# 16-head attention with q and k rows from padded weights in four 32-row strips, as fp32r parts

## The edit

q and k of a group of four heads are projected with weights padded so that each head has a strip of 32 rows: its 8 rows three times, then zeros. ScalarE rounds the projection to fp32r with a sign and a bias per row, VectorE adds the rest, and so a strip holds high and low parts as 24 rows; q and k differ in which part each row holds. Both score matmuls now read 24 or 26 rows of fp32r straight from there. Nothing goes through DRAM. A slot makes two 512-wide maxima blocks in neighbouring banks, and one instruction reduces both (1024 elements, 256 of them); two transposed blocks go with them, in an order of strips set by TURN. The negated maxima are added to q by TensorE (identity matmuls, two more rows per strip). Transposes, copies of v and output projections are taken four blocks at a time. The output projection of the second sequence ends this phase, where it was in the local phase before, and the local phase has a few more waits.

```diff
-SPLIT = 3
-QK_ROWS = SPLIT * SPLIT * DH0
-PAD_ROWS = -(-QK_ROWS // STRIP) * STRIP
-AUG = PAD_ROWS + SPLIT
-LEAD = 44
+QK_ROWS = 3 * DH0
+AUG = QK_ROWS + 2
...
-        bank = [ctx.enter_context(nc.psum_tensor(f"bank{i}", [P, BANK], F32)) for i in range(8)]
+        psum = ctx.enter_context(nc.psum_tensor("psum", [P, 8, BANK], F32))
+        bank = [psum[:, i, :] for i in range(8)]
...
-        UH, HALVES, QT = H0 // 2, SEQ // BANK, BANK // P
-        xT = rb("a_xT", [P, SEQ])
-        parts = [rb(f"a_parts{j}", [P, SPLIT, SEQ], BF16) for j in range(2)]
-        rest = rb("a_rest", [P, 2, BANK])
-        augq = [rb(f"a_augq{u}", [AUG, HALVES, UH, BANK], BF16) for u in range(2)]
-        augk = [rb(f"a_augk{u}", [AUG, UH, SEQ], BF16) for u in range(2)]
...
+        wqk = rb("a_wqk", [P, 2, NG, P])
+        aug = rb("a_aug", [P, 2, 3])
...
+        near = [rb(f"a_near{i}", [P, BANK], F32R) for i in range(2)]
+        rows = [[rb(f"a_rows{j}{i}", [P, SEQ], F32R) for i in range(3)] for j in range(2)]
+        shifted = [rb(f"a_shifted{i}", [P, BANK], F32R) for i in range(2)]
         vaug = [rb(f"a_v{b}", [P, TPB, H0, STRIP]) for b in range(NB)]
-        PROBS = 9
+        PROBS = 12
...
+        nmax = [rb(f"a_nmax{i}", [P, QT, GH, STRIP], F32R) for i in range(2)]
...
+        SLOTS = len(UNITS) * PER
+        LEAD, PVLAG, BEGIN = PER + 3, 3, -2
+        END = SLOTS + LEAD + 22
+        TURN = (2, 0, 3, 1)
+        soon, later = {}, {}
+
+        def at(table, slot, *use):
+            table.setdefault(slot, []).append(use)
+
+        for m in range(SLOTS):
+            at(later, m, "max", m)
+            for t in (2 * m, 2 * m + 1):
+                at(soon, m + LEAD, "s", t)
+        for G in range(NB * NG):
+            for i in range(4):
+                at(soon, PER * HALVES * (G - 1) + 4 + 7 * i if G else -1 + i // 3, "qk", G, i)
...
-                    mm(bank[m % 3][:, :], augq[au][0:PAD_ROWS, part, hu, qt * P:(qt + 1) * P],
-                       augk[au][0:PAD_ROWS, hu, half * BANK:(half + 1) * BANK], start=True,
-                       stop=True).then_inc(a_smax, 1)
...
-                    mm(bank[3 + t % 3][:, :], augk[au][:, hu, kt * P:(kt + 1) * P], augq[au][:, half, hu, :],
-                       start=True, stop=True).then_inc(a_sT, 1)
...
+            def score(t):
+                u, r = divmod(t, 2 * PER)
+                b, g, half = UNITS[u]
+                kt, hh = divmod(r, GH)
+                strip = slice(hh * STRIP, hh * STRIP + AUG)
+                out = open_soon(("s", t))
+                pe.wait_ge(a_act, sturn["shift", u] + 1)
+                mm(out, rows[1][u // 2 % 3][strip, kt * P:(kt + 1) * P], shifted[u % 2][strip, :], start=True,
+                   stop=True).then_inc(a_soon, 1)
...
+                    G, half = divmod(u, HALVES)
+                    qt, hh = r // GH, TURN[r % GH]
+                    strip = slice(hh * STRIP, hh * STRIP + QK_ROWS)
+                    out = open_later(("max", m))
+                    pe.wait_ge(a_qk, 4 * G + 3 + half)
+                    for i in range(HALVES):
+                        q0 = half * BANK + qt * P
+                        done = mm(out[i], rows[0][G % 3][strip, q0:q0 + P],
+                                  rows[1][G % 3][strip, i * BANK:(i + 1) * BANK], start=True, stop=True)
+                        if i:
+                            done.then_inc(a_later, 1)
+                        if pieces:
+                            score(pieces[i][1])
...
+                    elif kind == "qk":
+                        G, i = use[1:]
+                        j, half = 1 - i // 2, i % 2
+                        out = open_soon(use)
+                        pe.wait_ge(ld_wqk, 16 * 2)
+                        pe.wait_ge(a_act, sturn["x", G // NG, half] + 1)
+                        mm(out, wqk[:, j, G % NG, :], xT[G // NG][:, half * BANK:(half + 1) * BANK], start=True,
+                           stop=True).then_inc(a_soon, 1)
...
+                        mm(out, identr[:, :], rows[0][G % 3][:, half * BANK:(half + 1) * BANK], start=True, stop=False)
+                        pe.wait_ge(a_neg, u + 1)
                         for q in range(QT):
-                            done = tr(bank[7][:, q * P:(q + 1) * P], oT[:, q * P:(q + 1) * P], ident[:, :])
-                        done.then_inc(a_full, 1)
+                            done = mm(out[:, q * P:(q + 1) * P], nmax[u % 2][:, q, :, :].rearrange("p h c -> p (h c)"),
+                                      identr[:, :], start=False, stop=(q == QT - 1))
...
+                        act.activation(near[n % 2][:, :], out, ACTF.Identity, scale=aug[:, j, 1:2],
+                                       bias=aug[:, j, 2:3]).then_inc(a_act, 1)
...
-                vec.tensor_copy(parts[j][:, 0, cols], src[:, :]).then_inc(v_own, dv.up())
+            for b in range(NB):
+                vec.memset(vaug[b][:, :, :, :], 0.0).then_inc(v_own, dv.up())
                 dv.wait_ge(v_own, dv.steps)
-                vec.tensor_tensor(rest[:, half, :], src[:, :], parts[j][:, 0, cols], ALU.subtract).then_inc(freed, 1)
-                dv.wait_ge(freed, place["qk", j, half] + 1 if b else 2 * j + half + 1)
-                vec.tensor_copy(parts[j][:, 1, cols], rest[:, half, :]).then_inc(v_own, dv.up())
-                dv.wait_ge(v_own, dv.steps)
-                vec.tensor_tensor(parts[j][:, 2, cols], rest[:, half, :], parts[j][:, 1, cols],
-                                  ALU.subtract).then_inc(a_split, 1)
...
+                        vec.scalar_tensor_tensor(rows[j][G % 3][:, half * BANK:(half + 1) * BANK], bank[4 + k % 3],
+                                                 aug[:, j, 0:1], near[n % 2][:, :].bitcast(F32), ALU.mult,
+                                                 ALU.add).then_inc(a_qk, 1)
...
+                        vec.reduce_max(mx[u % 2][:, qt, hh:hh + 1],
+                                       psum[:, 2 * (k % 2):2 * (k % 2) + 2, :].rearrange("p a k -> p (a k)"),
+                                       AXX).then_inc(a_dve, 1)
+                        if r == PER - 1:
+                            dv.wait_ge(a_dve, k + 1)
+                            if u >= 2:
+                                dv.wait_ge(a_soon, sturn["shift", u - 2] + 1)
+                            hi, lo = (nmax[u % 2][:, :, :, c] for c in (QK_ROWS, QK_ROWS + 1))
+                            vec.tensor_scalar(hi, mx[u % 2][:, :, :], -1.0, None, ALU.mult).then_inc(v_own, dv.up())
+                            dv.wait_ge(v_own, dv.steps)
+                            vec.scalar_tensor_tensor(lo, mx[u % 2][:, :, :], -1.0, hi.bitcast(F32), ALU.mult,
+                                                     ALU.subtract).then_inc(a_neg, 1)
...
-                for i in range(SPLIT):
-                    for half in range(HALVES):
-                        sync.dma_start(augq[u][i * rows:(i + 1) * rows, half, :, :],
-                                       src_q[:, :, half * BANK:(half + 1) * BANK]).then_inc(landed, 16)
-                sp.wait_ge(a_stored[b][1], 16)
-                sync.dma_start(augk[u][0:rows, :, :], src_k).then_inc(landed, 16)
-                for i in range(1, SPLIT):
-                    for s in range(SPLIT):
-                        sync.dma_start(augk[u][i * rows + s:(i + 1) * rows:SPLIT, :, :],
-                                       src_k[(s + i) % SPLIT:rows:SPLIT, :, :]).then_inc(landed, 16)
...
+                pe.wait_ge(b_rotq, n)
+                pe.wait_ge(b_kTc, max(n - 1, 0))
                 mm(bank[2][:, :], h, wqkv[l][:, 0:INNER], start=True, stop=True).then_inc(b_q, 1)
                 pe.wait_ge(b_pTa, max(n - 2, 0))
+                pe.wait_ge(b_rotk, n)
...
-                    tr(bank[7][:, 0:P], z[:, TPB + r, :], ident[:, :]).then_inc(o_zTT, 1)
...
-                    mm(bank[7][:, P:2 * P], zT[r % 2][:, :], wout0, start=True, stop=True).then_inc(o_zo, 1)
...
+    row = np.arange(P) % STRIP
+    part = row // DH0
+    tail = (row >= QK_ROWS) & (row < AUG)
+    near = np.stack([np.where(part < 2, 1, -1), np.where(part == 1, -1, 1)])
+    c["c_aug"] = np.stack([near < 0, near, np.stack([0 * tail, tail])], 2).transpose(1, 0, 2).astype(f)
...
+    for name in ("q", "k"):
+        heads = a[f"W{name}"].reshape(D, H0, 1, DH0).repeat(3, 2).reshape(D, H0, QK_ROWS)
+        strips = np.zeros((D, H0, STRIP), heads.dtype)
+        strips[:, :, :QK_ROWS] = heads
+        a[f"c_w{name}"] = strips.reshape(D, NG, P)
```

More of the change, by code:

```diff
@@ L134, in program @@
         oT = rb("a_oT", [P, BANK])
[L135 to L138, removed]
+        mx = [rb(f"a_mx{i}", [P, QT, GH]) for i in range(2)]
+        nmax = [rb(f"a_nmax{i}", [P, QT, GH, STRIP], F32R) for i in range(2)]
         rden = rb("a_rden", [P, QT, GH])
-        scratch = [nc.dram_tensor(f"a_scratch{j}", [NB, P, SPLIT, SEQ], BF16).ap() for j in range(2)]
+        zT = [rb(f"a_zT{i}", [P, BANK]) for i in range(2)]
@@ L160, in program @@
```

(217 more changed lines are left out.)

343 lines of the change are left out of this document (54 added, 289 removed).

## What the kernel has to compute

```python
def _L0_attn_ref(x, mask, Wq, Wk, Wv, Wout):          # x: (2, 1024, 128), 16 heads of 8
    q = (x @ Wq).reshape(n, s, H, DH)
    k = (x @ Wk).reshape(n, s, H, DH)
    v = (x @ Wv).reshape(n, s, H, DH)
    attn = jnp.einsum('nqhd,nkhd->nqkh', q, k) * scale
    attn = jax.nn.softmax(attn, axis=-2)
    z = jnp.einsum('nqkh,nkhd->nqhd', attn, v).reshape(n, s, d)
    return x + jnp.einsum('nqd,de->nqe', z, Wout)
```

## The kernel as it stood

| what | value |
|---|---|
| time, median of 3 runs | 1471.66 us (1471.52 to 1472.86) |
| profiled execution, its own time | 1470.78 us |
| its span in the trace | 1469.0 us |
| TensorE busy | 1186.4 us (81%) |
| VectorE busy | 982.0 us (67%) |
| ScalarE busy | 778.3 us (53%) |
| maxima (L346), 512 of 128x512 | 320.0 us busy, 680 ns each |
| exponentials (L293), 512 of 128x512 | 274.4 us busy, 600 ns each, starting between 93.1 and 519.1 us |
| TensorE waiting for the gathered rows (L230) | 48.8 us, once |
| TensorE waiting for rows of maxima (L242) | 17.0 us, twice |
| granted TensorE clock, 0 to 80 / 80 to 150 / 150 to 250 / 250 to 350 us | 0.62 / 0.80 / 0.95 / 1.00 |

### Its profile

One profiled execution on the slowest core, in us unless ns is written; L12 is line 12 of the kernel. 1 busy time (PEld: TensorE's weight loads), 2 busy tenths in 40 slices (PEclk: granted clock), 3 DMA queues, 4 the chain that ended last, 5 costly groups with the idle time before them and its releaser, 6 DMA issues.

```text
span 1469.0 us, 22267 instructions
## 1 busy us (share of the span) xinstructions
PE 1186.4 (81%) x8320; PEld 720.3 (49%) x8352; DVE 982.0 (67%) x2431; ACT 778.3 (53%) x1672; POOL 328.6 (22%) x309
## 2 busy tenths in 40 slices
PE   2296879999999977778787788786677768988997
PEld 1022223223322235556565566566445457777996
DVE  8295878989988467788788888885455453422413
ACT  1034657767666745677666687763232235423432
POOL 9202000000000044444444544441222100000001
PEclk7568989999999989999999999997789889999999
DMA  2732003011000000000000000000300000000000
GB/s 69 130 91 82 23 22 66 1 35 32 2 1 2 1 1 1 8 2 1 1 1 1 2 30 2 1 2 0 90 22 8 0 1 0 1 1 1 15 1 15
DMA packets 27127, 28.14 MB, mean 19 GB/s; under 512 B 5986, under 2 KB 22156, under 8 KB 26636
## 3 DMA queue, kind: packets, MB, share of 16 engines
q1 hardware_dynamic: 27020, 26.73, 7.2%
HBM read 22.33 MB, written 4.19 MB: 18 GB/s over the span
## 4 chain that ended last, share of the span: by engine, by line
PE 44%; DVE 38%; ACT 6%; issue 5%; SPq 3%; DMA 2%; POOL 1%; POOLq 0%; DVEq 0%; ACTq 0%
PE bank L1116 8%; PE bank L200 7%; DVE a_mx L346 6%; PE bank L230 5%; PE bank L242 5%; DVE b_mx L923 3%; DVE b_t L826 2%; PE bank L620 2%; DVE b_ss L830 2%; DVE b_r L871 2%; PE bank L1104 2%; PE bank L1106 2%; PE bank L1105 2%; ACT c_p L1234 2%; PE bank L1175 2%
## 5 line engine op out<-in xcount | busy, mean ns | idle before, releaser
L293 ACT ACTIVATE a_p<-bank 128x512 f32<-128x512 f32 x512 | 274.4, 600 | 220.8 <-PE bank L242 220.3
L346 DVE TENSOR_REDUCE a_mx<-bank 128x1 f32<-128x512 f32 x512 | 320.0, 680 | 86.3 <-PE bank L230 86.3
L230 PE MATMUL bank<-a_augk,a_augq 96*128 96x512 bf16 x512 | 208.1, 409 | 58.1 <-DMA a_augk<-a_scratch 48.8
L242 PE MATMUL bank<-a_augq,a_augk 99*128 99x512 bf16 x512 | 194.9, 388 | 19.4 <-DMA a_augq<-a_mpart 17.0
L230 PEld LDWEIGHTS bank<-a_augk,a_augq 96*128 96x128 bf16 x512 | 50.9, 99 | 229.3 <-DVE a_mx L346 145.9
L200 PE MATMUL bank<-a_p,a_v 128*32 128x512 f32 x1024 | 137.5, 609 | 0.0
L1221 ACT ACTIVATE d_h<-bank 128x512 f32<-128x512 f32 x128 | 74.1, 598 | 105.3 <-PE bank L1106 101.1
L1116 PE MATMUL bank<-d_pj,d_h 128*128 128x128 f32 x1024 | 120.7, 276 | 8.3 <-ACT d_h L1221 8.3
L1116 PEld LDWEIGHTS bank<-d_pj,d_h 128*128 128x128 f32 x1024 | 117.9, 192 | 12.1 <-ACT d_h L1221 10.8
L1384 DVE SCALAR_TENSOR_TENSOR x<-bank,d_w,x 128x128 f32<-128x128 f32 x128 | 36.0, 344 | 125.9 <-PE bank L1116 125.9
L980 POOL TENSOR_TENSOR b_r<-b_t 128x512 f32<-128x512 f32 x64 | 81.3, 1271 | 133.5 <-DVE b_t L828 133.5
(11 more groups left out here) (226 smaller groups left out, 2450.1 us busy)
## 6 DMA issues: line engine op xcount, KB each, us to landing
a_augq<-a_scratch SPq DMA_DIRECT2D x24, 192.0 KB
a_scratch<-a_parts SPq DMA_DIRECT2D x4, 768.0 KB, 3.3
a_augk<-a_scratch SPq DMA_DIRECT2D x24, 128.0 KB
b_rot<-in_c_rot SPq DMA_DIRECT2D x2, 1024.0 KB, 6.8
d_fc_in<-in_fc_w SPq DMA_DIRECT2D x8, 256.0 KB, 2.6
d_pj<-in_proj_w SPq DMA_DIRECT2D x8, 256.0 KB, 5.0
a_augk<-a_scratch SPq DMA_DIRECT2D x4, 384.0 KB
b_wqkv<-in_wqkv SPq DMA_DIRECT2D x2, 768.0 KB
```

Source lines behind the costliest of these rows:

```text
L230: mm(bank[m % 3][:, :], augq[au][0:PAD_ROWS, part, hu, qt * P:(qt + 1) * P], augk[au][0:PAD_ROWS, hu, half * BANK:(half + 1) * BANK], star ...
L242: mm(bank[3 + t % 3][:, :], augk[au][:, hu, kt * P:(kt + 1) * P], augq[au][:, half, hu, :], start=True, stop=True).then_inc(a_sT, 1)
L293: act.activation(probs[t % PROBS][:, :], bank[3 + t % 3][:, :], ACTF.Exp, scale=1.0 / float(DH0) ** 0.5).then_inc(a_exp, 1)
L346: vec.reduce_max(mx[u % 2][:, half, c:c + 1], bank[m % 3][:, :], AXX).then_inc(a_max, 1)
```

## On the chip

Run time went up by 13.8%.

| | before | changed kernel |
|---|---|---|
| time, median | 1471.59 us (1469.2 to 1472.86, 4 runs) | 1673.37 us (1666.85 to 1682.25, 4 runs) |
| ratio | | 1.1377, 95% interval 1.1321 to 1.1433 |
| span of the profiled execution | 1469.0 us | 1664.7 us |
| first maximum matmul | 64.6 us | 13.4 us |
| exponentials, first to last start | 93.1 to 519.1 us | 48.4 to 715.4 us |

A forecast was written before the change was run, and what follows sets the result against it. The attention phase was taken to be paced by VectorE with strips overlapping: 16 + 16 x 22 + 25 + 15 ends it at 408 us instead of 522; without overlap 480. Predicted 1367 us, range 1335 to 1425.

The forecast's parts named there:

- the likeliest case: Attention phase: strips overlap, TensorE falls to 20 or 21 us, VectorE sets the pace at 22 us a unit.
- the strongest way to the slower side: Attention phase: no overlap, clock near 0.8, 33 us a unit, 1535 us in total; slower by over 0.2% had chance 0.06.
- the terms with overlap: Attention phase: 16 + 16 x 22 + 25 of lead + 15 of tail, ending at 408 us instead of 522, 114 us gained.
- those without: Attention phase without overlap: 16 units of 26.5 us, ending at 480 us, 42 us gained.
- Overlap of strips: Attention score matmuls: neighbours in different 32-row strips overlap, taking TensorE from 26.5 to 20 or 21 us; likelier, not complete.
- The early start: Start of attention: first maximum near 16 us instead of 64.6, limited by loads, transposes and four projections; about 48 us.
- The pace at full clock without overlap: Attention steady state: TensorE work one after another takes 26.5 us a unit, so the phase ends at 480 us.
- The term for TensorE's work: Attention unit: 15 us of score matmuls, 8 us of values, 3.4 us of projections, shift and transposes, 26.5 us in all.
- VectorE and the wide maxima: Attention steady state: a 1024-wide maximum costs 1.13 us, 18.1 us a unit, within 20.8 us of VectorE.
- The phases behind: Local phase after attention: loses a few interleaved matmuls, 3 us.

## Review

### Why the prediction was wrong

Main cause: the score matmuls of the changed kernel read 24 or 26 rows of the array instead of 96 or 99, and with such matmuls TensorE was granted 0.52 of its clock (near 1.2 GHz) instead of 1.00 (2.4 GHz) from 250 to 350 us, a stretch in which it was over 90% busy in both kernels. Cutting nothing but the rows in the kernel before, from 96 and 99 to 24, brought its clock from 1.00 to 0.50 and its time from 1467.66 to 1774.42 us; letting the changed kernel read all 128 rows, with all else kept, brought its clock from 0.52 to 1.00 and its time from 1673.37 to 1455.59 us. The time adds up. With all 128 rows and no overlap the changed kernel takes 16 us less than the kernel before (1471.57 us), thin score matmuls (24 or 26 rows) add 350 us, and their overlap takes 132 us off: together the 202 us that were lost.

- **The forecast and where it failed.** Forecast was 1367 us (1335 to 1425), measured 1673.37 us. The step that failed is the clock: the sum of the likeliest case, 22 us for a unit of 32 slots with VectorE setting the pace, took every matmul of TensorE at its pitch at 2.4 GHz, because the kernel before had a clock of 1.00 there. A unit took 41.7 us (the exponentials ran from 48.4 to 715.4 us, 16 units) at a clock of 0.52 to 0.62 (50 to 650 us). The prediction named thin matmuls holding the clock down as the strongest way to the slower side, at 0.8 and without overlap for 1535 us, and gave slower 0.06. That the clock falls was right there; that there is no overlap, the size (0.8) and the chance were not. The profile of before could not price it: it had no long stretch of 24-row matmuls. Two sums are loose as well: the terms with overlap add up to 1355 us and those without to 1427 us, and 1367 lies between them; and 8 x 0.22 + 1.0 is 2.76 us, while the trace shows 2.85 us for four slots.
- **The price of the clock.** The eight value matmuls, which nothing in the change touches, went from 1.06 to 1.94 us. Four slots went from 2.85 to 4.73 us, though the thin score matmuls run partly side by side. With the rows as the difference and no overlap on either side (every score matmul in the same strip of 24 or 26 rows, against all 128 rows), the changed kernel took 1805.77 and 1455.59 us: 350 us for the rows.
- **Overlap of strips.** Forecast as likelier than not, and right that it happens: matmuls in different strips start within 0.02 us of each other, and with all in one strip the kernel took 1805.77 us, so overlap gives back 132 us of those 350. What it is worth at full clock stays open. The forecast had counted it as 72 us at full clock; even in a stretch where the clock was high (104 to 107 us), four slots took 2.84 us, no less than before, since scores then wait for the exponentials that free their banks (0.46 us at 105.8 us in one such wait). That part is argued from a short stretch, as in no run with overlap did the clock stay up for long.
- **The early start.** Forecast 16 us for the first maximum in place of 64.6 us; measured 13.4 us. Right in size, and a real gain, hidden by the clock. It was to be limited by loads, transposes and projections; in the trace VectorE clearing buffers is 49.6% of the chain of the first 16 us (two fills of a_v, 3.5 us each, and those of a_nmax), and it took up the first part of q or k only at 11.0 us.
- **The pace at full clock without overlap.** Forecast 26.5 us for a unit of 32 slots and a phase end at 480 us. With all rows read, the exponentials ran from 41.5 to 512.5 us, 471 / 16 = 29.4 us a unit. The term for TensorE's work was right: it was busy for 90.9 us of 100, 0.909 x 29.4 = 26.7 us. What was missing are 2.7 us a unit of waiting. Of these about 1.6 us are waits for VectorE, which in the new order must finish a 1.22 us maximum and then a 0.67 us part of q or k before TensorE may go on (26.1 us of such waits between 40 and 500 us); the rest was not taken apart. So of 51.6 us of early start 45 us went, and the rest of the change is worth 1.1% (ratio 0.9891, interval 0.9851 to 0.9931).
- **VectorE and the wide maxima.** Forecast 1.13 us a maximum; measured 1.22 us alone and about 1.14 us in a row. Right, and of no use here: in the changed kernel VectorE was busy for 47 us in 100 and waited for TensorE.
- **The phases behind.** Forecast 3 us of gain. From the last exponential to the end 949.9 us went to 949.3 us: none to be seen.

The Trainium skill, page "TensorE: Matmul & The Clock Gate", section "The HAM clock gate", says that a gate sets the clock by how busy the engine has been, and puts the levels at 1.2 and 2.4 GHz. The two levels agree with the traces (a pitch of 0.43 and 0.22 us for 512 columns). That a busy engine gets the higher level does not agree: with 24 rows it was busy for 100 us of 100 and got 0.50. The same page, section "Why this matters for your kernels", says of small contractions that a single matmul of 32 rows takes the time of one of 128 and that the gain is in running strips together. By this the change should win on TensorE; the traces agree in the time of one matmul at the same level (0.43 us for 24 rows and for 96 at the low one) and in the overlap (starts within 0.02 us), but the clock itself halved.

Open: why the clock came back to the higher level in some stretches of the kernels with thin matmuls. In the changed kernel it was 0.84 from 190 to 200 us; in the kernel before with only the maxima cut to 24 rows it was 1.00 from 500 to 680 us and 0.50 from 250 to 500 us, with the same matmuls and TensorE always busy. Open too is how many rows are enough, and whether the count of rows does it or that a matmul of up to 32 rows stands in one strip of the array: no score matmul between 26 and 96 rows was run.

### What to carry to other kernels

Matmuls over few rows can cost more than their idle rows: here they took the clock of the whole engine, and so nearly doubled the time of the other matmuls of the phase (1.06 to 1.94 us for eight value matmuls). Before packing heads into strips, or making operands smaller, read the granted clock of a stretch that already does so, and if there is none, run the kernel with nothing but the rows cut; that one run would have settled this case. When TensorE bounds a phase, the form with more rows can be the faster one: here score matmuls of 96 and 99 rows in bf16 (24 of them zeros) and of 128 rows in fp32r ran at 1.00; whether 24 rows padded with zeros to 128 would, was not tried.

### What the runs showed of the hardware

- Busy is not enough for the clock: with 24-row score matmuls TensorE was busy for 300 of 300 us (250 to 550 us) at 0.50.
- It is not in proportion, and not fixed by the mix: with half of the score matmuls at 24 rows and half at 99 (bf16), the clock was 0.50 from 250 to 500 us and 1.00 from 500 to 680 us, TensorE busy all the time; with 26 and 128 rows in fp32r it was 0.59 from 250 to 350 us.
- The rows do not change a matmul's time at a given level: at the low one 512 columns in bf16 took 0.43 us with 24 rows and with 96 or 99.
- Strips that ran side by side did not bring the clock up: 0.52 with overlap and 0.52 without, 250 to 350 us.
- Thin and full score matmuls in turn cost extra at each change: at the lower level the pitch was 0.53 us (bf16, 24 and 99 rows) and 0.72 us (fp32r, 26 and 128 rows) where thin ones follow each other at 0.43 us; at the higher level it was 0.32 us instead of 0.22 us (bf16).
